# Local attention on one core: mask copies, two value tiles and the feed-forward's ScalarE steps at other places in the order

## Chip, cores, metric

The kernel runs on one core of a Trainium2 chip. The metric is the device time in microseconds of one execution, the median of several.

## What is computed

The reference runs four layers over 8 sequences of 512 tokens with 128 channels, each with a residual and a layer norm behind it: a state-space layer, a block of six local-attention and feed-forward layers, a second state-space layer, and a mixture of experts. The change lies in the second. Of one of its six layers:

```
qkv = shift_tokens(x) @ Wqkv                  # 16 heads of 64
q, k = rotary(l2norm(q) * qs), rotary(l2norm(k) * ksc)
sim = q @ k.T * 8, masked to a window of 32   # keys of this window and the one before
x = softmax(sim) @ v @ Wo + x
xn = layernorm(shift_tokens(x)) * g + bln
a, gate = split(xn @ W1 + b1)
x = (a * gelu(gate)) @ W2 + b2 + x
```

## The kernel before

Everything of the attention phase is in `local_attention_phase`. The work is 48 passes (`it`), six layers of eight sequences, and a pass has eight slots `h`, 0 to 7. Every engine runs its own `body(it, cur, prev, prev2)`, in which the order is written out by hand; the engines meet at counting semaphores. The passes overlap: in slot `h` of a pass the queries and keys of head pair `h` are projected and normed for sequence `it`, the scores of pair `h-3` are made, and pair `h-4` is turned and mixed (for small `h` these are pairs of the pass before). The layer norm and the gate of the feed-forward of pass `it-1` lie in slots 5 to 7, its up and down projections in slots 0 to 2 of the pass after. Passes 2 to 47 are a loop on each engine, passes 0, 1 and two closing ones are written out.

A slot does its attention in two halves, `f` 0 and 1, of four blocks of 64 queries. The chain of one half: the mask copy (ScalarE, `lay_mask`, L1186) writes the mask into PSUM `bank_s[f]`; `scores` (TensorE, L1006) adds the products onto it; `center` (VectorE, L1313 and L1317) takes the maximum away; `exponential` (ScalarE, L1179); `denominator` (VectorE, L1324 and L1329); `probabilities` (GpSimd, L1437). One slot later `turn` (TensorE, L1016) transposes into `bank_t`, `copy_turned` (ScalarE, L1193) copies that to `pT`, and `mix` (TensorE, L1034) multiplies with the values. There is one `bank_t`, one `bank_n` and one `bank_f`.

For the norm of queries and keys, `project` (L967, L968) fills `bank_b` and `bank_a`; `square_a` and `square_b` (ScalarE, L1157 and L1161) square them, GpSimd adds (L1411), `norm` (TensorE, L981) sums over the head into `bank_n`, and `inverse_norm` (ScalarE, Relu, Ln, Exp, L1167 to L1171) makes the factor. VectorE's `rotate` (L1299 to L1306) and GpSimd's `join` and `normalise` (L1416 to L1430) finish; SyncE's DMAs move the result to `qk`.

`bank_n` also takes the eight value tiles of a pass (`values`, L991, which ScalarE's `copy_values`, L1208, empties into `vtok`) and the second gate tile. The table `V_AT` says in which slot and at which of three places (0 ahead of the first scores, 1 behind the first mix, 2 at the slot's end) a tile is made:

```
V_AT = {0: {0: 0}, 1: {0: 1}, 2: {0: 2, 1: 3}, 4: {2: 4}, 5: {0: 5, 2: 6}, 6: {1: 7}}
```

and `norm` waits for the copy of a tile that was put into `bank_n` ahead of it:

```
early = [k for e, k in V_AT.get(h, {}).items() if e < 2]
if early:
    pe.wait_ge(v_copied.sem, v_copied.at(it, early[-1] + 1))
```

The feed-forward: `mean` (L1052, slot 5), `subtract_mean` (VectorE, L1337), `center_square` (ScalarE, L1212), `variance` (L1056, slot 6), `inverse_deviation` (ScalarE, Ln and Exp, L1216 and L1218), `scale_normed` (VectorE, L1341), `add_bias` (ScalarE, L1222, end of slot 6), which makes `at_xn`; then in slot 7 three `gate_up` matmuls (L1069) into `bank_f`, `bank_n`, `bank_f` and three `gelu` (ScalarE, L1228) between a load of the Gelu tables (L1245) and a load of the Exp and Ln tables (L1248). In slot 0 `linear_up` (L1078) makes three tiles in turn in the one `bank_f`; from the second on it waits for VectorE's `gated` (L1347), which writes `at_hid`. `down` (L1085) lies in slot 1, VectorE's `finish` (L1352) in slot 2, and the output projection of the attention (`attention_out`, L1046) in slots 2 to 4.

## Time and profile before

| what | value |
|---|---|
| median of 3 runs (lowest, highest) | 5839.54 us (5835.68, 5839.54) |
| the profiled execution | 5847.83 us |
| its span, first to last instruction | 5846.0 us |
| busy: TensorE, ScalarE, VectorE, GpSimd | 5154.8, 3889.6, 3851.1, 3964.2 us |
| attention phase, first projection to its last matmul | 654 to about 4791 us |
| one pass of its loop, mean of 45 | 85.09 us |

The span is what the profile sees of the execution; the 1.8 us beside it are start and end. A busy time counts the instructions alone. TensorE's is the sum of matmuls whose ends are modelled, so a small overlap of two is normal. In the views by time, the bracket behind an instruction is the idle time of that engine ahead of it and what ended it.

### The profile page before, as it was taken

To read this page: it belongs to the slowest core of one execution; us is meant where nothing else is said; L and a number is where in the kernel's file an instruction comes from. 1 tells how busy PE (TensorE), PEld (TensorE's weight loads), DVE (VectorE), ACT (ScalarE), POOL (GpSimd) and SP (SyncE) were. 2 spreads that over 40 slices of the span, in tenths; PEclk is the share of its full clock that TensorE was granted. 3 is DMA by queue.
4 is the path that set the end of the run, shared out by engine and by line. 5 is a ranking of instruction groups with operands and counts; after the bars stand their busy time and mean duration, and the time that the engine had idled before them with its cause. 6 is when DMAs were issued, how large, how long until landed. Compare 5 with 4: busy or idle time off the path is not lost. (4 is left out here: it accounts for less than half of the span.)

```text
span 5846.0 us, 115024 instructions
## 1 busy us (share of the span) xinstructions
PE 5154.8 (88%) x35572; PEld 2681.0 (46%) x35572; DVE 3851.1 (66%) x6603; ACT 3889.6 (67%) x6841; POOL 3964.2 (68%) x3460
## 2 busy tenths in 40 slices
PE   6777699999999999999999999999999976777699
PEld 2332355555555555555555555555555532332243
DVE  5777566666666666666666666666666644777665
ACT  5666477777777777777777777777777744666333
POOL 5778677777777777777777777777777733778500
PEclk8999899999999999999999999999999977999899
DMA  0000333343333343334333433333333310000000
GB/s 24 1 1 0 87 95 92 91 102 97 96 90 93 96 101 93 92 91 104 96 85 94 104 97 93 88 92 97 101 93 89 92 38 10 1 1 0 18 6 9
DMA packets 288612, 401.72 MB, mean 69 GB/s; under 512 B 99672, under 2 KB 107340, under 8 KB 288020
## 3 DMA queue, kind: packets, MB, share of 16 engines
q1 hardware_dynamic: 288468, 400.27, 27.2%
q14 instruction: 111, 0.91, 0.0%
q8 instruction: 33, 0.54, 0.0%
HBM read 24.72 MB, written 2.10 MB: 5 GB/s over the span
## 5 line engine op out<-in xcount | busy, mean ns | idle before, releaser
L1430 POOL TENSOR_TENSOR at_qn<-at_t,at_rn 128x512 f32<-128x512 f32 x768 | 976.5, 1292 | 722.0 <-ACT at_rn L1171 678.4
L1313 DVE TENSOR_REDUCE at_mx<-at_bank_s 128x4 f32<-128x384 f32 x768 | 425.6, 554 | 654.4 <-PE at_bank_s L1006 645.3
L1179 ACT ACTIVATE at_pr<-at_sc 128x384 f32<-128x384 f32 x768 | 397.0, 517 | 638.4 <-DVE at_sc L1317 635.9
L1006 PEld LDWEIGHTS at_bank_s<-at_qk 64*64 64x64 f32 x12288 | 541.1, 135 | 588.0 <-issue 588.0
L645 POOL TENSOR_TENSOR s_hc<-s_h,s_csb 128x512 f32<-128x512 f32 x512 | 637.3, 1269 | 233.0 <-DVE s_h L549 206.9
L1324 DVE TENSOR_REDUCE at_den<-at_pr 128x4 f32<-128x384 f32 x768 | 423.2, 551 | 513.1 <-ACT at_pr L1179 509.2
L1437 POOL TENSOR_TENSOR at_pr<-at_pr,at_rden 128x384 f32<-128x384 f32 x768 | 634.2, 826 | 183.5 <-DVE at_rden L1329 179.8
L1006 PE MATMUL at_bank_s<-at_qk 64*64 64x96 f32 x12288 | 690.3, 253 | 3.9 <-DMA at_qk<-at_qn 3.9
L1411 POOL TENSOR_TENSOR at_sq<-at_sq 128x512 f32<-128x512 f32 x384 | 487.0, 1268 | 193.7 <-ACT at_sq L1161 192.1
L1034 PE MATMUL at_bank_o<-at_pT,at_vals 96*64 96x64 f32 x12288 | 542.6, 232 | 71.3 <-ACT at_pT L1193 70.9
L262 PE MATMUL s_bank_y<-s_hc,ident 128*128 128x512 f32 x1024 | 546.4, 661 | 57.1 <-DVE s_y L507 57.1
L1016 PEld LDWEIGHTS at_bank_t<-ident,at_pr 128*96 128x96 f32 x3072 | 365.2, 128 | 434.5 <-issue 430.6
L981 PE MATMUL at_bank_n<-at_sq,at_heads 128*128 128x512 f32 x768 | 408.7, 614 | 154.1 <-ACT at_vtok L1208 140.2
L1034 PEld LDWEIGHTS at_bank_o<-at_pT,at_vals 96*64 96x64 f32 x12288 | 436.4, 141 | 169.4 <-issue 89.0
L420 ACT ACTIVATE s_bank_d<-s_delta,s_decay 128x512 f32<-128x512 f32 x512 | 346.3, 688 | 232.5 <-DVE s_h L549 218.9
L1416 POOL TENSOR_TENSOR at_t<-at_t 128x512 f32<-128x512 f32 x384 | 487.1, 1269 | 0.0
L1418 POOL TENSOR_TENSOR at_t<-at_t 128x512 f32<-128x512 f32 x384 | 486.5, 1267 | 0.0
L967 PE MATMUL at_bank_b<-at_xs,at_w_qk 128*128 128x512 f32 x768 | 456.0, 678 | 17.8 <-issue 9.6
L1016 PE MATMUL at_bank_t<-ident,at_pr 128*96 128x128 f32 x3072 | 464.0, 274 | 2.7 <-POOL at_pr L1437 2.6
L549 DVE TENSOR_TENSOR_SCAN s_h<-s_bank_d,s_dBx 128x512 f32<-128x512 f32 x384 | 447.4, 1206 | 19.9 <-ACT s_bank_d L420 19.5
L1193 ACT ACTIVATE at_pT<-at_bank_t 96x512 f32<-96x512 f32 x768 | 448.9, 585 | 5.7 <-PE at_bank_t L1016 4.2
L1317 DVE TENSOR_TENSOR at_sc<-at_bank_s,at_mx 128x384 f32<-128x384 f32 x768 | 428.2, 558 | 30.7
(189 smaller groups left out, 9739.9 us busy)
## 6 DMA issues: line engine op xcount, KB each, us to landing
at_qk<-at_qn SPq DMA_DIRECT2D x1536, 128.0 KB, 2.4
at_vals<-at_vtok SPq DMA_DIRECT2D x384, 192.0 KB, 2.5
at_vals<-at_vtok SPq DMA_DIRECT2D x384, 128.0 KB, 2.5
at_vals<-at_vtok SPq DMA_DIRECT2D x288, 64.0 KB, 2.1
at_xs<-xT SPq DMA_DIRECT2D x48, 128.0 KB, 2.3
at_w_qk<-in_at_w_qkv SPq DMA_DIRECT2D x96, 64.0 KB, 2.1
at_fs<-xT SPq DMA_DIRECT2D x48, 128.0 KB, 2.2
at_xs<-xT SPq DMA_DIRECT2D x48, 127.8 KB, 2.3
```

Of the source, the lines that this page charges most:

```text
L262: pe.matmul(bank_y[c][:, :], const["ident"][:, :], hc[:, n % RING, c, :], start=(n == 0), stop=(n == NSTATE - 1)).then_inc(hc_used.sem, 1)
L645: pool.tensor_tensor(hc[:, n % RING, c, :], h[:, n % RING, c, :], csb[:, n % RING, :], ALU.mult).then_inc(hc_ready.sem, 1)
L967: pe.matmul(bank_b[:, :], half_weights(h, 1), xs[:, :], start=True, stop=True).then_inc(rt_ready.sem, 1)
L1006: mm = pe.matmul(bank_s[f][rows, i * KB:(i + 1) * KB], qk[rows, r, u, 0, LOOK + c:LOOK + c + QB], qk[rows, r, u, 1, c:c + KB], start=False ...
L1016: mm = pe.transpose(bank_t[0:KB, i * P:(i + 1) * P], pr[:, f, i * KB:(i + 1) * KB], const["ident"][:, :])
L1034: mm = pe.matmul(bank_o[a * HD:(a + 1) * HD, k * QB:(k + 1) * QB], vals[:, k, c:c + HD], pT[:, f, i * P + a * QB:i * P + (a + 1) * QB], st ...
L1193: act.activation(pT[:, f, :], bank_t[0:KB, :], ACT.Copy).then_inc(pt_copied.sem, 1)
L1411: pool.tensor_tensor(sq[:, 0, :], sq[:, 0, :], sq[:, 1, :], ALU.add).then_inc(sqadd_ready.sem, 1)
L1416: pool.tensor_tensor(t[:, j, 0, :], t[:, j, 0, :], t[:, j, 1, :], ALU.subtract).then_inc(joined.sem, 1)
L1418: pool.tensor_tensor(t[:, j, 2, :], t[:, j, 2, :], t[:, j, 3, :], ALU.add).then_inc(joined.sem, 1)
L1430: pool.tensor_tensor(qn[:, j, half, :], t[:, j, 2 * half, :], rn[:, :], ALU.mult)\
L1437: pool.tensor_tensor(p3, p3, rden[:, f, :].unsqueeze(2).to_broadcast([P, HALF, KB]), ALU.mult)\
```

## The change

ScalarE keeps all its instructions, in another order. In every slot the first mask copy goes from behind the first exponential to behind `inverse_norm`; the second stays behind the second exponential. The second `copy_turned` of a slot goes ahead of that, and in slot 7 between the second and the third Gelu. `inverse_deviation` (slot 6) goes behind `copy_turned`, `center_square` (slot 5) ahead of the two late mask copies. Value tile 3 is made in slot 3 in place of slot 2, and value tile 7 at the first place of slot 6 in place of the second. On TensorE the third `gate_up` goes from behind the first mix of slot 7 to behind the second turn; on VectorE the first `denominator` of slot 7 goes behind the second `center`. No instruction is added or taken away.

```
@@ -683,7 +683,7 @@
     NORM_SHIFT = 2.0 ** 30
     PASSES = DEPTH * SEQS
     V_TILES = T // P
-    V_AT = {0: {0: 0}, 1: {0: 1}, 2: {0: 2, 1: 3}, 4: {2: 4}, 5: {0: 5, 2: 6}, 6: {1: 7}}
+    V_AT = {0: {0: 0}, 1: {0: 1}, 2: {0: 2}, 3: {0: 3}, 4: {2: 4}, 5: {0: 5, 2: 6}, 6: {0: 7}}
     V_MOVES = 16 * (3 * V_TILES - 1)
     QK_MOVES = 16 * 4
     with ExitStack() as ctx:
@@ -1113,8 +1113,6 @@
                     if h == 7 and e == 0:
                         gate_up(it - 1, 0, it, cur)
                         gate_up(it - 1, 1, it, cur)
-                    if h == 7 and e == 1:
-                        gate_up(it - 1, 2, it, cur)
 
             def body(it, cur, prev, prev2):
                 for h in range(SLOTS):
@@ -1132,6 +1130,8 @@
                     extra(it, h, 1, cur, prev, prev2)
                     if turned:
                         turn(it, h - 4, 1)
+                    if h == 7 and prev:
+                        gate_up(it - 1, 2, it, cur)
                     if cur:
                         norm(it, h, prev)
                     if scored:
@@ -1243,31 +1243,34 @@
                         square_b(it, h)
                     if h == 7 and prev:
                         act.preload_act_table_set(GELU_SET)
-                        for i in range(HT):
-                            gelu(it - 1, i)
+                        gelu(it - 1, 0)
+                        gelu(it - 1, 1)
+                        if turned:
+                            copy_turned(it, h - 4, 1)
+                        gelu(it - 1, 2)
                         act.preload_act_table_set(EXP_LN_SET)
                     if 0 in v:
                         copy_values(it, v[0])
                     if scored:
                         exponential(it, h - 3, 0)
+                    if 1 in v:
+                        copy_values(it, v[1])
+                    if turned and not (h == 7 and prev):
+                        copy_turned(it, h - 4, 1)
+                    if h == 6 and prev:
+                        inverse_deviation(it - 1)
+                    if cur:
+                        inverse_norm(it, h)
+                    if h == 5 and prev:
+                        center_square(it - 1)
+                    if scored:
                         if cur or h < 2:
                             lay_mask(it, h - 2, 0)
-                    if h == 6 and prev:
-                        inverse_deviation(it - 1)
-                    if 1 in v:
-                        copy_values(it, v[1])
-                    if turned:
-                        copy_turned(it, h - 4, 1)
-                    if cur:
-                        inverse_norm(it, h)
-                    if scored:
                         exponential(it, h - 3, 1)
-                        if cur or h < 2:
-                            lay_mask(it, h - 2, 1)
                     if 2 in v:
                         copy_values(it, v[2])
-                    if h == 5 and prev:
-                        center_square(it - 1)
+                    if scored and (cur or h < 2):
+                        lay_mask(it, h - 2, 1)
                     if h == 6 and prev:
                         add_bias(it - 1)
 
@@ -1371,8 +1374,11 @@
                     if prev and h == 5:
                         subtract_mean(it - 1)
                     if scored:
-                        denominator(it, h - 3, 0)
+                        if h < 7:
+                            denominator(it, h - 3, 0)
                         center(it, h - 3, 1)
+                        if h == 7:
+                            denominator(it, h - 3, 0)
                     if prev2 and h == 0:
                         gated(it - 2, 2)
                     if prev and h == 4:
```

ScalarE in slot 6 of the loop, from behind the first exponential, before (`at_pr<-at_sc` is an exponential, `at_pT` the turned copy, `at_bank_s0` and `at_bank_s1` are the first and second mask copy, `at_rn` the norm's three steps, `at_rstd` the deviation's two):

```order
L1186 ACTIVATE at_bank_s0<-at_mask 128x384
L1216 ACTIVATE at_rstd<-at_bank_f,eps 128x512
L1218 ACTIVATE at_rstd<-at_rstd 128x512
L1203 REGISTER_ALU
L1208 ACTIVATE at_vtok<-at_bank_n 128x512
L1193 ACTIVATE at_pT<-at_bank_t 96x512
L1167 ACTIVATE at_rn<-at_bank_n,at_floor 128x512
L1169 ACTIVATE at_rn<-at_rn,at_floor 128x512
L1171 ACTIVATE at_rn<-at_rn,unshift 128x512
L1179 ACTIVATE at_pr<-at_sc 128x384
L1186 ACTIVATE at_bank_s1<-at_mask 128x384
L1222 ACTIVATE at_xn<-at_xn,at_chan 128x512
```

The same place now, from the first exponential on:

```order
L1179 ACTIVATE at_pr<-at_sc 128x384
L1193 ACTIVATE at_pT<-at_bank_t 96x512
L1216 ACTIVATE at_rstd<-at_bank_f,eps 128x512
L1218 ACTIVATE at_rstd<-at_rstd 128x512
L1167 ACTIVATE at_rn<-at_bank_n,at_floor 128x512
L1169 ACTIVATE at_rn<-at_rn,at_floor 128x512
L1171 ACTIVATE at_rn<-at_rn,unshift 128x512
L1186 ACTIVATE at_bank_s0<-at_mask 128x384
L1179 ACTIVATE at_pr<-at_sc 128x384
L1186 ACTIVATE at_bank_s1<-at_mask 128x384
L1222 ACTIVATE at_xn<-at_xn,at_chan 128x512
```

The value copy is gone from between (it is now ahead of the exponential), the turned copy stands ahead of the deviation, and the first mask copy behind the norm.

ScalarE in slot 7 of the loop, from the load of the Gelu tables, before:

```order
L1245 ACT_TABLE_LOAD
L1227 ISA
L1228 ACTIVATE at_hid<-at_bank_f,at_chan 114x512
L1227 REGISTER_ALU
L1228 ACTIVATE at_hid<-at_bank_n,at_chan 114x512
L1227 REGISTER_ALU
L1228 ACTIVATE at_hid<-at_bank_f,at_chan 113x512
L1248 ACT_TABLE_LOAD
L1176 REGISTER_ALU
L1179 ACTIVATE at_pr<-at_sc 128x384
L1186 ACTIVATE at_bank_s0<-at_mask 128x384
L1193 ACTIVATE at_pT<-at_bank_t 96x512
```

And now:

```order
L1245 ACT_TABLE_LOAD
L1227 ISA
L1228 ACTIVATE at_hid<-at_bank_f,at_chan 114x512
L1227 REGISTER_ALU
L1228 ACTIVATE at_hid<-at_bank_n,at_chan 114x512
L1193 ACTIVATE at_pT<-at_bank_t 96x512
L1227 REGISTER_ALU
L1228 ACTIVATE at_hid<-at_bank_f,at_chan 113x512
L1251 ACT_TABLE_LOAD
L1176 REGISTER_ALU
L1179 ACTIVATE at_pr<-at_sc 128x384
L1167 ACTIVATE at_rn<-at_bank_n,at_floor 128x512
```

The turned copy (`at_pT`) stands ahead of the third Gelu and the second load, no longer behind the exponential and the mask copy; there are two loads as before.

TensorE in slot 6 of the loop, from the first turn to the norm, before:

```order
L1016 MATMUL at_bank_t<-ident,at_pr 96x128 x4
L1056 MATMUL at_bank_f<-at_csq,mean 128x512
L1000 REGISTER_ALU
L1006 MATMUL at_bank_s0<-at_qk 64x96 x8
L1034 MATMUL at_bank_o<-at_pT,at_vals 64x64 x8
L990 REGISTER_ALU
L991 MATMUL at_bank_n<-at_w_v,at_xs 128x512
L1016 MATMUL at_bank_t<-ident,at_pr 96x128 x4
L976 REGISTER_ALU
L981 MATMUL at_bank_n<-at_sq,at_heads 128x512
```

And now:

```order
L1016 MATMUL at_bank_t<-ident,at_pr 96x128 x4
L990 REGISTER_ALU
L991 MATMUL at_bank_n<-at_w_v,at_xs 128x512
L1056 MATMUL at_bank_f<-at_csq,mean 128x512
L1000 REGISTER_ALU
L1006 MATMUL at_bank_s0<-at_qk 64x96 x8
L1034 MATMUL at_bank_o<-at_pT,at_vals 64x64 x8
L1016 MATMUL at_bank_t<-ident,at_pr 96x128 x4
L976 REGISTER_ALU
L981 MATMUL at_bank_n<-at_sq,at_heads 128x512
```

The value matmul (`at_bank_n<-at_w_v,at_xs`) is no longer between the first mix and the second turn, but ahead of the variance and the first scores.

## Rows read from the trace of the kernel before

**Rows 1.** The page of the profile: its first line.
```profile
span 5846.0 us, 115024 instructions
```
**Rows 2.** Busy time by stretch: window, length, busy us by engine (instructions), TensorE clock, DMA.
```profile
900.00:4900.00 4000.00, 3703.58 (x30886) 2062.84 (x30886) 2570.54 (x4717) 2866.03 (x5173) 2837.09 (x2530) 0.96 0.36 91
```
**Rows 3.** Waits between 1000 and 4600 us: total, times, longest, in us.
```profile
PE at_bank_n L981 <- ACT at_vtok L1208: 125.0, 85, 1.9
PE at_bank_o L1034 <- ACT at_pT L1193: 62.6, 42, 1.5
```
**Rows 4.** TensorE in order of time: start, length, instruction [idle before <- releaser], us.
```profile
2509.57 0.69 PE L1034 MATMUL at_bank_o<-at_pT,at_vals 96*64 96x64 f32 x16 [1.49 <-ACT at_pT L1193]
...
2539.64 1.13 PE L981 MATMUL at_bank_n<-at_sq,at_heads 128*128 128x512 f32 x2 [1.08 <-ACT at_vtok L1208]
...
2572.60 1.02 PE L967 MATMUL at_bank_b<-at_xs,at_w_qk 128*128 128x512 f32 x2
...
2580.56 1.13 PE L981 MATMUL at_bank_n<-at_sq,at_heads 128*128 128x512 f32 x2 [1.86 <-ACT at_vtok L1208]
...
2586.85 1.02 PE L1069 MATMUL at_bank_f<-at_xn,at_w 128*114 128x512 f32 x2
...
2602.97 1.11 PE L1078 MATMUL at_bank_f<-at_xn,at_w 128*114 128x512 f32 x2
```
**Rows 5.** Busy time by stretch, behind the three waits (the clock is the sixth number group).
```profile
2539.60:2543.90 4.30, 4.26 (x38) 2.40 (x39) 1.57 (x3) 3.50 (x7) 1.61 (x3) 1.00 0.76 199
2580.50:2585.50 5.00, 4.94 (x36) 2.89 (x37) 2.44 (x5) 4.16 (x9) 1.73 (x2) 0.66 0.69 194
...
2594.90:2599.30 4.40, 4.16 (x21) 1.96 (x22) 2.38 (x6) 3.22 (x6) 2.83 (x3) 0.61 0.00 0
```
**Rows 6.** ScalarE in order of time: the first table load of a pass, three passes.
```profile
892.47 1.28 ACT L1245 ACT_TABLE_LOAD   x1
...
975.87 1.28 ACT L1245 ACT_TABLE_LOAD   x1
...
4721.57 1.28 ACT L1245 ACT_TABLE_LOAD   x1
```
**Rows 7.** ScalarE in order of time, slots 6 and 7 of one pass.
```profile
2577.85 0.52 ACT L1179 ACTIVATE at_pr<-at_sc 128x384 f32<-128x384 f32 x1 [1.57 <-DVE at_sc L1317]
...
2579.93 0.58 ACT L1208 ACTIVATE at_vtok<-at_bank_n 128x512 f32<-128x512 f32 x1
...
2581.72 0.69 ACT L1167 ACTIVATE at_rn<-at_bank_n,at_floor 128x512 f32<-128x512 f32 x1 [0.74 <-PE at_bank_n L981]
...
2583.95 0.53 ACT L1179 ACTIVATE at_pr<-at_sc 128x384 f32<-128x384 f32 x1
...
2584.80 0.70 ACT L1222 ACTIVATE at_xn<-at_xn,at_chan 128x512 f32<-128x512 f32 x1
...
2586.62 0.60 ACT L1157 ACTIVATE at_sq<-at_bank_a 128x512 f32<-128x512 f32 x1 [0.63 <-PE at_bank_a L968]
...
2588.20 1.28 ACT L1245 ACT_TABLE_LOAD   x1
2589.49 0.69 ACT L1228 ACTIVATE at_hid<-at_bank_f,at_chan 114x512 f32<-114x512 f32 x1
...
2591.39 0.69 ACT L1228 ACTIVATE at_hid<-at_bank_f,at_chan 113x512 f32<-113x512 f32 x1 [0.63 <-PE at_bank_f L1069]
...
2593.38 0.52 ACT L1179 ACTIVATE at_pr<-at_sc 128x384 f32<-128x384 f32 x1
```
**Rows 8.** VectorE, then TensorE, in order of time, slot 0 of an earlier pass.
```profile
985.00 0.55 DVE L1324 TENSOR_REDUCE at_den<-at_pr 128x4 f32<-128x384 f32 x1 [1.59 <-ACT at_pr L1179]
...
986.13 0.75 DVE L1299 SCALAR_TENSOR_TENSOR at_t<-at_bank_b,at_scales,at_sines 128x512 f32<-128x512 f32 x1 [0.28 <-POOL at_qn L1430]
...
988.77 0.74 DVE L1347 SCALAR_TENSOR_TENSOR at_hid<-at_bank_f,at_chan,at_hid 114x512 f32<-114x512 f32 x1
...
989.57 1.11 PE L1078 MATMUL at_bank_f<-at_xn,at_w 128*114 128x512 f32 x2 [0.51 <-DVE at_hid L1347]
```

## The prediction

> **What bounds the kernel now.** I read the page first. The span is 5846.0 us [rows 1], and 4000 us of it, from 900 to 4900, belong almost wholly to the attention phase, where TensorE is busy for 3704 us at a mean clock of 0.96, ScalarE for 2866 and GpSimd for 2837 [rows 2]. So TensorE sets the pace there, and what can be won is its waits and its slow clock. The list of waits gives two that are not small: the norm matmul behind a copy of a value tile (85 times, 125.0 us) and the mix behind a copy of turned probabilities (42 times, 62.6 us) [rows 3]. In order of time they are three a pass [rows 4]: A, the norm of slot 2, 1.08 us; B, the norm of slot 6, 1.86; C, the second mix of slot 7, 1.49. Each costs some 0.2 more than its row shows, since a matmul otherwise starts before the modelled end of the one ahead.
>
> The granted clock behind them differs: 1.00 behind A, 0.66 over 5.0 us behind B, 0.61 over 4.4 us behind C [rows 5]. These are the levels 2.4 and 1.2 GHz mixed over a stretch; what B loses by it is 0.34 x 5.0 = 1.7 us, and C 0.39 x 4.4 = 1.7. A wait of 1.08 was followed by no fall, waits of 1.49 and 1.86 were.
>
> A pass is measured from one first table load to the next: 892.47 to 4721.57 are 45 passes, so 85.09 each; one early pass (892.47 to 975.87) takes 83.40 with the same instructions [rows 6]. The difference is the clock's, so this is a term that varies by 2 us on its own.
>
> **The change part by part.** I cut the pass at three points of rows 4 and 7: the start of slot 6 (2572.60), the bias copy of the layer norm, `add_bias` (2584.80), and the second up-projection of slot 0 (2602.97). Before, the three stretches are 12.2, 18.2 and, from 85.37 for that pass, 55.0.
>
> Stretch 1, slot 6 to `add_bias`. Value tile 7 moves from behind the first mix to ahead of the variance matmul, its copy to ahead of the exponential, and the two deviation steps go behind the copy of turned probabilities. So the norm no longer waits for that copy: B goes. But the first exponential hangs on the scores through VectorE [rows 7], and these now have one more matmul ahead of them, 0.86 us by the pitch of full-clock matmuls of 512 columns (1.02 long less the overlap [rows 4]). It began 5.25 into the slot, now 6.1. From it ScalarE has a chain without a hole: exponential, turned copy and the two deviation steps, 2.1 (in the row a mask copy stands in the turned copy's place); Relu, Ln, Exp of the norm, 2.2; the first mask copy, 0.42; second exponential and mask copy, 0.85 [rows 7]. Sum 5.6, so `add_bias` starts at 6.1 + 5.6 = 11.7. Gain 0.5. TensorE now gets there sooner: it reached the gate matmul after 14.25, with 2.06 of waiting and 1.7 of slow clock in it [rows 4, 5], so 10.5 without. `add_bias` ends at 11.7 + 0.7, and the gate matmul waits about 2.0. **B comes back as a wait for the layer norm**, which before was hidden.
>
> Stretch 2, `add_bias` to the up-projection. ScalarE stays behind from here on: copy of the mix and first square 1.2 (1.82 less a wait of 0.63), turned copy, square and the switch 1.6, load to first Gelu 1.3, first to last Gelu 1.9 (the 0.63 of waiting is now filled by the turned copy), Gelu and load to the exponential 2.0, exponential 0.43, norm 2.2, mask copy 0.42, second exponential 0.54 [rows 7]. Then VectorE: denominator to rotation 1.13, rotation to gated product 2.64, product to TensorE 0.80 [rows 8]. Sum 16.1 against 18.2. C is gone, because the turned copy now stands ahead of the last Gelu, the load, the exponential and the mask copy: 2.0 + 0.43 + 0.42 = 2.8 us sooner, more than the 1.49 that the mix waited. But 16.1 is a chain that no TensorE order shortens: from gate to up TensorE needs 16.12 less 1.9 of wait C, and 1.7 of slow clock, 12.5 [rows 4, 5], and is given 15.3. So 2.8 of waits remain: some 0.7 at the first turn of slot 0, because the first denominator of slot 7 is now behind the second center, 0.2 at the third gate matmul, and 1.9 at the up-projection (0.51 in rows 8).
>
> Stretch 3, the rest. Value tile 3 moves from slot 2 to slot 3, ahead of its output projection, so wait A goes: -1.3. In slots 0 to 5 the first mask copy now lies between the norm and the second exponential; that exponential, its denominator and the next rotation are 0.42 later in every slot. Slots 3, 4 and 5 have cover, since there the turned copy waits for TensorE's own turn. Slot 2 has VectorE's last residual of the pass before ahead of its center, and there the mix waits some 0.5. Three matmuls no longer follow short ones: -0.2. The mask copies themselves end over 2 us ahead of the scores that need them: nothing. The square of the deviation moves ahead of a mask copy with the variance a slot away: nothing. On SyncE's queue value tile 7 leaves sooner and tile 3 one slot later, both a slot or more ahead of the mixes that read them: nothing. 55.0 - 1.0 = 54.0.
>
> Sum with no slow clock: 11.7 + 16.1 + 54.0 = 81.8. The new pass has two waits of about 2.0 and 1.9, longer than C, both of the size after which the clock fell. If it falls after both, fully, 1.7 + 1.7 less 0.2 that the third gate matmul's wait takes up gives 85.0. Before, the same account gives 82.8 with no slow clock (85.37 - 3.4, plus 0.8 of waits at the third gate matmul and the up-projection which it hid), so on average the clock took 85.09 - 82.8 = 2.3, about two thirds of 3.4. I take two thirds of 3.2, that is 2.1: **83.9 a pass**, 1.2 less than now. For 46 loop passes 55 us; the first two passes have waits of the same kind, and I give them 2, between 0 and 4.5. So -57: 5790.8 against the profiled execution's own 5847.8, and 5782.5 against the median of the runs, which is 8.3 below that execution. I forecast **5783 us**. What a measurement can tell from no change is 0.2%, 12 us.
>
> By the Trainium skill's page "ScalarE: Activation LUTs", section "What ACT_TABLE_LOAD costs", a switch is about 2.66 us with its drain. The trace has 2.0 from the last Gelu to the exponential, and goes in as that; by the page each of the two switches would be up to 0.7 longer and a pass 85.3.
>
> **The rivals.** First, the clock stays up: the two new waits are followed by no fall or a short one, as in the pass of 83.40. Then 81.8 to 82.5 a pass, at the low end 46 x 3.3 + 2 = 154 us less: 5686. For it: one early pass shows it. Against: the clock of 0.66 and 0.61 behind both waits over 1.4 [rows 5]. By the Trainium skill's page "TensorE: Matmul & The Clock Gate", section "HAM oscillation — how this bites in real kernels", the clock falls after pauses between bursts of matmuls that are longer than these; by that rule neither wait would cost clock and the time would be this one. The trace does not agree: it has 0.66 behind 1.86 us.
>
> Second, no change: passes settle again at the 85.3 where the later passes of this trace stand (2588.20 in rows 7 and 4721.57 in rows 6 are 25 passes of 85.33). Both waits keep their falls and a pass is 84.8 to 85.4. At 85.33: +0.24 x 46 = +11, less 2: 5849. For it: the waits are longer than C; against: 2.9 us of waits and order are really gone.
>
> Third, slower: the 0.42 by which the second exponential is late is not covered in slots 1, 3, 4 and 5 either. Its place is the second mix, which waits for the turned copy, which now stands behind the first exponential alone. It decides once the center of a slot is over 1.4 us late (0.5 until the turned copy is behind the turn, and 0.9 of scores after it). Then each of four slots loses 0.5 as slot 2 does: 83.9 + 2.0 = 85.9, +37 - 2: 5875.
>
> That the change doesn't do what it says would be a copy under the Gelu tables that needs a table load of its own: two more switches, 4 us a pass. The order of instructions has two loads a pass, as before, so I give it nothing of weight.
>
> **How the numbers follow.** Forecast, 82.5 to 84.8 a pass: 0.58. Clock stays up: 0.14. Settles at 85.3: 0.15. Slower: 0.10, and 0.03 for what I have not seen, on that side. Faster by over 0.2% are the first two, 0.72; within 0.2% is the third, 0.15; slower the rest, 0.13. The range leaves out the lower part of the second case and the upper part of the slow one: 5695 to 5852. The forecast alone would hold 5718 to 5824.
>
> **What would show it.** The norm's waits for value copies are gone from the list of waits, and the second mix of slot 7 with them. In their place stand the gate matmul waiting for `at_xn` (some 2.0 a pass) and the up-projection waiting for `at_hid` (1.9), and a turn waiting for GpSimd (0.7). ScalarE has no hole from the first exponential of slot 6 to the second of slot 7. The pass is 83 to 85, with a clock under 0.7 behind some of the two waits. Wrong would be: the two waits absent or under 1 us; a pass below 81.8; a mix waiting in slots 3 to 5.

## The result, and the profile after

The changed kernel takes 5702.32 us (median of 4 runs, 5696.81 to 5705.08) against 5839.54: a ratio of 0.9762, 95% interval 0.9745 to 0.9779. That is 137 us less where 57 were forecast. The direction was right and the time lies in the range, but the size is off by more than half. The profiled execution took 5704.14 us against 5847.83, and its span is 143.6 us shorter [rows 1].

The page's first line (the 46 instructions more than before are semaphore instructions of TensorE, one a loop pass), then busy time by stretch (columns as in [rows 2]):
```profile
span 5702.4 us, 115070 instructions
```
```profile
900.00:4900.00 4000.00, 3712.92 (x31204) 2057.09 (x31203) 2645.28 (x4851) 2960.69 (x5330) 2943.23 (x2626) 0.98 0.36 91
```
The mean clock over this stretch is 0.98 where it was 0.96, so part of the gain is the clock's. The list of waits, TensorE, 1000 to 4600:
```profile
PE at_bank_f L1069 <- ACT at_xn L1222: 76.2, 44, 1.7
PE at_bank_f L1078 <- DVE at_hid L1350: 74.0, 43, 1.7
PE at_bank_o L1034 <- ACT at_pT L1193: 10.9, 45, 0.3
PE at_bank_t L1016 <- POOL at_pr L1443: 9.5, 44, 2.2
```
The norm's waits for value copies (125.0 us [rows 3]) are gone, and of the mix's 62.6 only 10.9 are left, which belong to slot 2. In their place stand the gate matmul waiting for `at_xn` and the up-projection waiting for `at_hid`, both longer than wait C was. TensorE in order of time, one pass from slot 6 to slot 6, and the up-projection of the pass behind it:
```profile
2524.32 1.02 PE L967 MATMUL at_bank_b<-at_xs,at_w_qk 128*128 128x512 f32 x2
...
2536.72 1.08 PE L1069 MATMUL at_bank_f<-at_xn,at_w 128*114 128x512 f32 x2 [1.73 <-ACT at_xn L1222]
...
2546.23 0.64 PE L1016 MATMUL at_bank_t<-ident,at_pr 128*96 128x128 f32 x4 [0.17 <-POOL at_pr L1443]
...
2551.73 1.11 PE L1078 MATMUL at_bank_f<-at_xn,at_w 128*114 128x512 f32 x2 [1.72 <-DVE at_hid L1350]
...
2573.76 0.69 PE L1034 MATMUL at_bank_o<-at_pT,at_vals 96*64 96x64 f32 x16 [0.24 <-ACT at_pT L1193]
...
2605.71 1.02 PE L967 MATMUL at_bank_b<-at_xs,at_w_qk 128*128 128x512 f32 x2
...
2633.12 2.05 PE L1078 MATMUL at_bank_f<-at_xn,at_w 128*114 128x512 f32 x2 [1.73 <-DVE at_hid L1350]
```
The last row is the same instruction behind the same wait as at 2551.73, but it takes 2.05 instead of 1.11. The granted clock drops from 2.4 to 1.2 GHz there for a few microseconds and then comes back; I call this a fall. The clock behind these waits, by stretch (first a gate wait, then the up-projection's wait at 2551.73, then the one at 2633.12; the clock is the third number from the end):
```profile
2536.70:2541.10 4.40, 4.38 (x42) 2.51 (x42) 3.49 (x6) 4.37 (x8) 4.05 (x5) 1.00 0.29 67
2551.70:2556.10 4.40, 4.37 (x42) 2.62 (x43) 3.45 (x7) 2.91 (x5) 3.26 (x3) 1.00 0.84 196
2632.00:2636.40 4.40, 3.28 (x7) 1.83 (x8) 3.27 (x6) 1.07 (x3) 3.51 (x3) 0.62 0.79 184
```
So two waits of equal length can be followed by the full clock, or by a fall. This fall costs TensorE 0.38 x 4.4 = 1.7 us, as much as those in [rows 5]. ScalarE's first table load of a pass, four in a row, gives the pass:
```profile
1555.11 1.28 ACT L1245 ACT_TABLE_LOAD   x1
...
1636.51 1.28 ACT L1245 ACT_TABLE_LOAD   x1
...
1719.58 1.28 ACT L1245 ACT_TABLE_LOAD   x1
...
1800.97 1.28 ACT L1245 ACT_TABLE_LOAD   x1
```
They are 81.40, 83.07 and 81.39 apart. Most of the trace goes like this: two passes of 81.39, and a third with one fall, 1.68 longer. The loop's first load and its last, 46 passes later, are:
```profile
817.40 1.28 ACT L1245 ACT_TABLE_LOAD   x1
...
4586.31 1.28 ACT L1245 ACT_TABLE_LOAD   x1
```
That is a mean of 81.93. Before, the same reading, from the row below to the 4721.57 of [rows 6], gives 85.06, with 83.40 in passes without a fall. 46 x (85.06 - 81.93) = 144, which is the whole difference of the spans.
```profile
808.84 1.28 ACT L1245 ACT_TABLE_LOAD   x1
```

**Counting the falls.** To see where they come, I took for every wait of TensorE over 0.4 us between 900 and 4500 the granted clock of the 4.5 us behind it. It was either 1.00 (no fall) or under 0.75 (a fall). The table has the waits that matter; the others, of 0.4 to 1.1 us, had none. In the runs below a "wait filled" holds matmuls whose results nobody reads; they write a bank that is written anew before it is used.

| kernel | wait (length, us) | falls behind it |
|---|---|---|
| before | A (1.08) | 0 of 42 |
| before | B (1.87) | 35 of 42 |
| before | C (1.49) | 28 of 42 |
| after | gate (1.73) | 0 of 43 |
| after | up-projection (1.72) | 14 of 44 |
| e4, first mask copy back | gate (1.72), up (1.72) | 0 of 43, 11 of 44 |
| e3, value tile 7 back | gate (0.84), up (1.72) | 0 of 43, 6 of 44 |
| e6, a matmul more in slot 3 | gate (1.73), up (1.72) | 0 of 43, 8 of 44 |
| e2, turned copy back | gate (1.73), mix (1.52), up (0.9) | 0 of 44, 1 of 44, 0 of 43 |
| e9, before, a matmul more | B (1.87), C (1.49) | 23 of 42, 17 of 42 |
| e13, before, B filled | C (1.49) | 20 of 43 |
| e14, before, C filled | B (1.87) | 30 of 42 |
| e10, gate wait filled | up-projection (1.72) | 14 of 44 |
| e11, up-projection's wait filled | gate (1.73) | 0 of 44 |
| e12, shorter chain | gate (1.73) | 0 of 45 |
| e15, gate wait longer | gate (2.15) | 3 of 43 |
| e16, before, C filled, B shorter | B (1.44) | 0 of 43 |

### The profile page after: what moved, and what is told of

The parts are those of the page before. It is cut to its first block and busy times, and to the rows that moved or that the text cites. A ratio compares the mean times of both kernels' runs of the same rounds, so it can differ in the third digit from the quotient of the medians.

```text
span 5702.4 us, 115070 instructions
## 1 busy us (share of the span) xinstructions
PE 5056.8 (89%) x35572; PEld 2631.5 (46%) x35572; DVE 3809.9 (67%) x6603; ACT 3886.3 (68%) x6841; POOL 3953.8 (69%) x3460
## 5 line engine op out<-in xcount | busy, mean ns | idle before, releaser
L1436 POOL TENSOR_TENSOR at_qn<-at_t,at_rn 128x512 f32<-128x512 f32 x768 | 961.0, 1272 | 587.3 <-ACT at_rn L1171 488.8
L1006 PE MATMUL at_bank_s<-at_qk 64*64 64x96 f32 x12288 | 675.4, 249 | 1.2 <-DMA at_qk<-at_qn 1.2
L1034 PE MATMUL at_bank_o<-at_pT,at_vals 96*64 96x64 f32 x12288 | 526.9, 228 | 13.0 <-ACT at_pT L1193 12.2
L1016 PEld LDWEIGHTS at_bank_t<-ident,at_pr 128*96 128x96 f32 x3072 | 351.4, 128 | 385.9 <-issue 365.7
L1016 PE MATMUL at_bank_t<-ident,at_pr 128*96 128x128 f32 x3072 | 476.5, 278 | 15.9 <-POOL at_pr L1443 15.8
L1034 PEld LDWEIGHTS at_bank_o<-at_pT,at_vals 96*64 96x64 f32 x12288 | 422.3, 137 | 107.1 <-issue 22.2
L967 PE MATMUL at_bank_b<-at_xs,at_w_qk 128*128 128x512 f32 x768 | 406.9, 611 | 14.6 <-DMA at_w_qk<-in_at_w_qkv 8.3
```

The costliest lines, as they stand in the source:

```text
L1006: mm = pe.matmul(bank_s[f][rows, i * KB:(i + 1) * KB], qk[rows, r, u, 0, LOOK + c:LOOK + c + QB], qk[rows, r, u, 1, c:c + KB], start=False ...
L1016: mm = pe.transpose(bank_t[0:KB, i * P:(i + 1) * P], pr[:, f, i * KB:(i + 1) * KB], const["ident"][:, :])
L1034: mm = pe.matmul(bank_o[a * HD:(a + 1) * HD, k * QB:(k + 1) * QB], vals[:, k, c:c + HD], pT[:, f, i * P + a * QB:i * P + (a + 1) * QB], st ...
L1436: pool.tensor_tensor(qn[:, j, half, :], t[:, j, 2 * half, :], rn[:, :], ALU.mult)\
```

## The experiments

The theory: the waits cost what the chain says, and the rest of the gain is that fewer waits are followed by a fall of the clock. The rivals put the gain on single parts of the change, or expect falls behind every wait of that size. Each kernel was timed in rounds beside the kernel before. That one's median was 5835 to 5849 from one group of rounds to the next, so kernels of different groups are compared by their ratios to it; 0.001 is 5.8 us.

**e1 and e5: the two waits of the changed kernel filled.**
```
+ if cur:                                  # ahead of the first gate_up of slot 7
+     pe.wait_ge(lv_ready.sem, lv_ready.at(ft, 1))
+     for _ in range(2):
+         pe.matmul(bank_f[:, :], const["mean"][:, :], cosines[:, 0, :], start=True, stop=True)
+ if e == 1 and cur:                       # ahead of the second linear_up of slot 0
+     pe.wait_ge(v_copied.sem, v_copied.at(it, 1))
+     for _ in range(2):
+         pe.matmul(bank_n[:, :], const["mean"][:, :], cosines[:, 0, :], start=True, stop=True)
```
e5 has one matmul in place of two in the second filling.

> The changed kernel, with two matmuls more on TensorE in each of its two long waits (ahead of the first gate matmul of slot 7 and ahead of the second up-projection of slot 0), whose results nothing reads; 1.72 us each time, where TensorE waited 1.73 and 1.72. Theory: the slow clock in a third of the passes (83.07 against 81.39 us) is the fall behind one of these two waits; with the waits filled no pass has a fall, all are 81.4, and the time is 26 us less than the changed kernel's 5702: 5676, give or take 8. Rival: the falls come from something else than idle time there (the small waits, the number of instructions); the pattern of 81.39 and 83.07 stays, and the time is 5702, or more by what the filling matmuls delay.

> The changed kernel with two filling matmuls ahead of the first gate matmul and, other than in the first filled kernel, only one ahead of the second up-projection, which starts 0.86 into that wait and so ends with it (0.86 us each). Theory: the falls come from the two waits; without them every pass is 81.4, and the time is 46 x 0.56 = 26 us under the changed kernel's 5702: 5676, give or take 8. Rival: the mean pass is held at 81.9 whatever is done (four kernels had it), falls come elsewhere, 5702.

e1: 5719.01 (ratio 0.9786, 0.9773 to 0.9799); all passes 82.27. e5: 5682.15 (0.9719, 0.9706 to 0.9732); all passes 81.40. Busy time by stretch, e1 and then e5:
```profile
1000.00:4500.00 3500.00, 3440.26 (x29197) 1920.11 (x29196) 2355.00 (x4382) 2651.98 (x4807) 2667.51 (x2384) 1.00 0.39 98
```
```profile
1000.00:4500.00 3500.00, 3439.21 (x29413) 1920.25 (x29412) 2380.25 (x4429) 2677.81 (x4860) 2692.55 (x2408) 1.00 0.39 99
```
The clock is 1.00 in both. e1 missed its forecast of 5676, though the falls went: its second filling starts 0.86 late, since it waits for the value copy, and two matmuls then hold the up-projection some 0.9 longer than `at_hid` does: that is the 82.27. With one matmul this is gone, and e5 is within its forecast. So the changed kernel's own chain is 81.4, and its falls cost 0.9762 - 0.9719 by the ratios, that is 25 us.

**e2, e3, e4: one part of the change undone each.**
```
  act.preload_act_table_set(GELU_SET)                  e2
  gelu(it - 1, 0)
  gelu(it - 1, 1)
- if turned:
-     copy_turned(it, h - 4, 1)
  gelu(it - 1, 2)
...
- if turned and not (h == 7 and prev):
+ if turned:
      copy_turned(it, h - 4, 1)
```
```
- 6: {0: 7}}                                           e3
+ 6: {1: 7}}
```
```
  exponential(it, h - 3, 0)                            e4
+ if cur or h < 2:
+     lay_mask(it, h - 2, 0)
...
  if scored:
-     if cur or h < 2:
-         lay_mask(it, h - 2, 0)
      exponential(it, h - 3, 1)
```

> The changed kernel, with the second turned copy of slot 7 back behind the exponential. Theory: ScalarE's chain from slot 6 to the up-projection sets the end, and the copy is 0.45 more in it than between two Gelus, where it filled a wait; the mix of slot 7 waits 1.7 again, but the up-projection waits that much less, so a pass is 81.85, 21 us more in all, 5723, with up to 40 more if the clock falls oftener. Rival: the mix's wait comes on top, 1.5 to 1.7 a pass, 5775 to 5780.

> The changed kernel, with value tile 7 back behind the first mix of slot 6. Theory: wait B went because the deviation steps now stand behind the copies, not because of the tile; the norm waits 0.4 for the copy, the exponential is 0.86 sooner and the copy is 0.48 more in ScalarE's chain, so a pass is 81.0 to 81.8 and the time 5685 to 5720. Rival: the tile's place was what removed B; about 2 us a pass come back, 5790.

> The changed kernel, with the first mask copy of every slot back behind the first exponential. Theory: that copy is in ScalarE's chain at either place, and elsewhere ScalarE has time to spare; a pass stays within 0.3 of 81.39 and the time within 15 of 5702. Rival: the later mask copies carry part of the gain, because the turned copy and the norm's three steps come 0.42 sooner in each of eight slots; without them a pass is 0.5 to 3 us longer and the time 5725 to 5840.

e2: 5698.55 (0.9754, 0.9741 to 0.9768), fall-free pass 81.87. e3: 5702.56 (0.9759, 0.9746 to 0.9772), 81.68. e4: 5701.97 (0.9756, 0.9743 to 0.977), 81.50. Each part is worth something to the chain: 0.48 the turned copy among the Gelus, 0.29 the place of value tile 7, 0.11 the first mask copy. None of it shows in the time, because each version also has fewer falls (1, 6 and 11 where the changed kernel has 14). e3 and e4 are within their forecasts; e2 is below both of its own. The list of waits of e2 shows the chain's side: C is back (half of the mix's 85 waits, 1.52 each), and the up-projection's wait has shrunk to 0.9:
```profile
PE at_bank_f L1069 <- ACT at_xn L1222: 74.5, 43, 1.7
PE at_bank_o L1034 <- ACT at_pT L1193: 74.3, 85, 1.5
PE at_bank_f L1078 <- DVE at_hid L1348: 37.4, 41, 0.9
```
The mask copies are the smallest of the three. Value tile 3, the third gate matmul and the first denominator were not tried alone.

**e6 and e9: one more 512-column matmul a pass in slot 3, in the changed kernel and in the one before.** No wait changes by it; the pass gets longer by the matmul's 0.86.
```
  if h == 3:
+     if e == 1 and cur:
+         pe.wait_ge(v_copied.sem, v_copied.at(it, 4))
+         pe.matmul(bank_n[:, :], const["mean"][:, :], cosines[:, 0, :], start=True, stop=True)
      attention_out(it, 2 + e)
```
e9 waits for `guarded.at(it, 3)` in place of the value copy.

> The changed kernel with one more matmul of 512 columns a pass (0.86 to 0.95 us), in slot 3, where TensorE is the bound and nothing waits; the two long waits stay. A pass without falls is then 82.3. Theory: how often the clock falls behind a wait depends on the length of the whole pass and not on the length of the wait, since passes came to a mean of 81.9 in four kernels and to 85.33 in the kernel before; with 82.3 the 81.9 is out of reach, falls become frequent, and the mean pass is 83.5 to 85.3: 5775 to 5857. Rival: falls stay what these waits brought, one pass in three; the mean pass is 82.85 and the time 5742, give or take 8.

> The kernel before, with one more 512-column matmul a pass in slot 3, whose result nothing reads. A fall-free pass of before is 83.39 and 46 loop passes cost 46 us for each 1.0. Theory: whether a wait is followed by a fall depends on the waits alone (1.49 and 1.86, untouched here), so that falls stay at one a pass: pass 85.9 (85.06 + 0.86), the time 5880 plus or minus 10. Rival: it depends on where the waits come to lie in the run of passes too, as the after kernel's versions suggest (none to one in three at like waits); then lengthening the pass changes the number of falls, a fall-free pass is 84.25, and the time is more than 12 us away from 5880: as low as 5803 with no fall, as high as 5957 with two a pass.

e6: 5732.19 (0.9801, 0.9788 to 0.9814), fall-free pass 82.25, 8 falls where the changed kernel has 14. Neither forecast held: I had thought that the rare falls were an accident of the pass's length, but they became rarer still. e9: 5877.29 (1.0059, 1.0045 to 1.0072). By its time the first theory held (5880 within 10), but the count speaks for the rival: 40 falls in 42 passes where the kernel before has 63. The waits were the same. The time comes out near because two falls in one pass cost little more than one. Before, a loop pass with a fall behind C alone is 1.1 longer than one without, behind B alone 1.8 on average, and with both 1.94; of the 46, 26 have both there and 10 in e9. Also, 7 of e9's falls behind B lasted twice as long as the others (2 of the 63 before), such as this one:
```profile
1314.00:1322.00 8.00, 7.96 (x43) 4.52 (x44) 4.76 (x7) 5.13 (x9) 4.06 (x4) 0.57 0.76 185
```
So the length of a wait alone does not decide; the run of passes around it has a share.

**e7, e13, e14, e16: the kernel before with B and C filled, B alone, C alone, and C filled with B shorter.**
```
  if early:
+     if h == 6 and prev:                                        B (e7, e13)
+         pe.wait_ge(lv_ready.sem, lv_ready.at(it - 1, 1))
+         pe.matmul(bank_f[:, :], const["mean"][:, :], cosines[:, 0, :], start=True, stop=True)
      pe.wait_ge(v_copied.sem, v_copied.at(it, early[-1] + 1))
...
+ if h == 7 and prev and cur:                                    C (e7, e14, e16)
+     pe.wait_ge(gate_ready.sem, gate_ready.at(it - 1, HT))
+     pe.matmul(bank_f[:, :], const["mean"][:, :], cosines[:, 0, :], start=True, stop=True)
...
+ if k == 7:                                                     ahead of value tile 7 (e16)
+     pe.matmul(bank_n[:, 0:256], xs[:, a * P:(a + 1) * P], w_v[:, f * 512:f * 512 + 256], start=True, stop=True)
```

> The kernel before, unchanged in its order, with one filling matmul in wait B (behind the first deviation step, ahead of the norm of slot 6) and one in wait C (ahead of the second mix of slot 7), whose results nothing reads; each takes 0.86 of a wait of 1.86 and 1.49. Theory: most of what the change gained is the clock; the same instructions without falls take 82.8 a pass, and the time falls by 46 x 2.3 = 106 us, to 5735. Rival: the gain is the waits themselves, the clock follows what is left of the waits; at least half of the falls stay and the time is over 5785.

> The kernel before with one filling matmul in wait B alone (end of slot 6; result read by nobody); wait C of 1.49 stays. With both filled it had no falls, 83.39 a pass and 5770; with neither 85.06 a pass. If the falls hang on B: no falls, 5765 to 5775. If each wait brings falls of its own, in equal parts: 84.2 a pass, 5800 to 5815. If they hang on C alone: as before, 5835 to 5846, with a clock under 0.7 behind C.

> The kernel before with one filling matmul in wait C alone (second mix of slot 7; result read by nobody); wait B of 1.86 stays. If the falls hang on C: no falls, 5765 to 5775. If each wait brings falls of its own, in equal parts: 84.2 a pass, 5800 to 5815. If they hang on B alone: as before, 5835 to 5846, with a clock under 0.7 behind B. If a fall needs both waits: no falls here and none with B filled. Rival from the after kernel, where the wait at the end of slot 6 never brought a fall: B brings none here either, 5765 to 5775.

> e14 (C filled, B of 1.87 left, a fall behind B in 30 of 42 passes, 5830) with a matmul of 256 columns ahead of the one of value tile 7, which overwrites it: B becomes 1.44, and a fall-free pass stays 83.39. Theory length: under some 1.5 to 1.7 B brings fewer falls, none to half as many: 5770 to 5800. Rival place: B keeps its falls whatever its length between 1.44 and 1.87: 5820 to 5838.

e7: 5769.92 (0.9863, 0.9848 to 0.9879). All passes are 83.39 at a clock of 1.00: two matmuls more a pass, and 79 us less than the 5849.23 of the kernel before in the same rounds. That lies between the two expectations. The falls went as the theory said, but the pass without them is 83.39 and not 82.8, and its list of waits says why:
```profile
PE at_bank_n L984 <- ACT at_vtok L1214: 45.6, 42, 1.1
PE at_bank_f L978 <- ACT at_rstd L1222: 34.2, 42, 0.8
PE at_bank_f L1081 <- DVE at_hid L1353: 20.9, 42, 0.5
PE at_bank_f L1072 <- ACT at_hid L1234: 19.4, 42, 0.5
```
The up-projection and the third gate matmul (the last two rows) wait 0.5 each in every pass, where before they did so in 13 and 15 of 41: there a fall hid them.

e13: 5792.77 (0.9903, 0.9889 to 0.9917). e14: 5830.16 (0.9968, 0.9957 to 0.9979). By the ratios, C's falls cost 23 us against e7 and B's 61, together 84. The kernel before with both loses 80, so the two waits bring their falls largely each by itself; a fall does not need both. e14's median lies between two of its forecasts (5815 and 5835), and the rival taken over from the changed kernel, that B brings none, is out.

e16: 5771.17 (0.9876, 0.9852 to 0.9901). With B cut from 1.87 to 1.43 all falls behind it are gone, and the time is e7's, without any matmul in B's pause. The list of waits, in which A and B share the first row:
```profile
PE at_bank_n L981 <- ACT at_vtok L1213: 105.7, 84, 1.4
```
At one place, then, the length of the wait does count.

**e10, e11, e15: which wait of the changed kernel has the falls.** e10 has e5's first filling alone, e11 its second alone. e15 is e11 with one more ScalarE copy ahead of `add_bias`:
```
  if scored and (cur or h < 2):
      lay_mask(it, h - 2, 1)
+     if h == 6 and prev:
+         act.activation(csq[:, 0:HALF * KB], mask[:, 1, :], ACT.Copy)
```

> The after kernel with two filling matmuls ahead of the first gate matmul alone (their results are read by nobody); the wait of 1.72 ahead of the up-projection stays. It had one fall of 1.68 in every third pass, 81.39 without. If the falls come from the gate wait: all passes 81.39, the time 5678 to 5684, up wait still 1.7. If they come from the up-projection's wait: every third pass still 83.07, the time 5700 to 5706. In between (each wait has a share): 5685 to 5699.

> The after kernel with one filling matmul ahead of the second up-projection of slot 0 alone (result read by nobody); the wait of 1.73 ahead of the gate matmul stays. If the falls come from the up-projection's wait: all passes 81.4, the time 5678 to 5684. If they come from the gate wait: every third pass still 83.07, the time 5700 to 5706. If a fall needs both waits: no falls here and none with the gate wait filled, both 5678 to 5684.

> e11 (up-projection's wait filled, gate wait left, no falls, 81.40 a pass, 5677) with one more ScalarE copy of 0.42 ahead of the bias copy of slot 6, into a buffer that nobody reads until it is written anew: the gate wait becomes 2.15, a fall-free pass 81.82. Theory length: a wait over some 1.8 at this place brings falls as B did; then up to 1.68 a pass comes back, 5715 to 5774, with a clock under 0.7 behind the gate wait. Rival place: the gate's place brings no falls at 2.15 either, all passes 81.82: 5693 to 5700.

e10: 5699.94 (0.9758, 0.9744 to 0.9771), every third pass still at 83.0 to 83.1. e11: 5677.27 (0.9714, 0.9701 to 0.9728), all passes 81.40. So every fall of the changed kernel comes from the up-projection's wait, none from the gate wait. The stretches behind two up-projection waits of e10, 1.72 each:
```profile
2629.80:2634.20 4.40, 4.37 (x42) 2.62 (x43) 3.45 (x7) 2.91 (x5) 3.26 (x3) 1.00 0.82 189
2711.20:2715.60 4.40, 4.38 (x16) 2.18 (x18) 2.38 (x5) 1.37 (x3) 3.19 (x3) 0.61 0.84 197
```
and the list of waits and the whole stretch of e11, with the gate wait as it was:
```profile
PE at_bank_f L1069 <- ACT at_xn L1225: 74.5, 43, 1.7
```
```profile
1000.00:4500.00 3500.00, 3364.67 (x29240) 1891.80 (x29238) 2380.41 (x4429) 2678.21 (x4859) 2692.41 (x2409) 1.00 0.40 99
```
e15: 5702.08 (0.9763, 0.9739 to 0.9788). The gate wait of 2.15 brings 3 falls in 43, where at 1.73 it brought none; fall-free passes are 81.81. So the length counts at this place too, and the time lies between the two forecasts. That the falls are so few, where B had 35 in 42, does not speak for the place: fall-free passes of 81.81 and three falls give a loop mean of 81.92, the one that the changed kernel, e2, e3, e4 and e10 come to as well (see "What stays open").

**e8 and e12: a shorter chain.** The path from `add_bias` to the up-projection is a chain, so I took two links out of it. In slot 7 the first mask copy goes behind the second exponential. In slot 0 TensorE makes the second scores ahead of the norm, and the second up-projection behind the norm. e8 also has e5's filling ahead of the gate matmul, e12 has no filling.
```
  if h == 0:                                   extra
-     linear_up(it - 2, e)
+     if e != 1 or not cur:
+         linear_up(it - 2, e)
...
+ if h == 0 and scored:                        body of TensorE
+     scores(it, h - 3, 1)
  if cur:
      norm(it, h, prev)
- if scored:
+ if h == 0 and cur and prev2:
+     linear_up(it - 2, 1)
+ if h > 0 and scored:
      scores(it, h - 3, 1)
...
- if cur or h < 2:                             body of ScalarE
+ if h < 7 and (cur or h < 2):
      lay_mask(it, h - 2, 0)
  exponential(it, h - 3, 1)
+ if h == 7 and cur:
+     lay_mask(it, h - 2, 0)
```

> The changed kernel with ScalarE's chain shortened and its end put behind other work: the first mask copy of slot 7 goes behind the second exponential; in slot 0 the second scores go ahead of the norm and the second up-projection behind it; two filling matmuls stand ahead of the first gate matmul. Theory: the chain ends 0.42 sooner, and 1.25 of the 1.72 that the up-projection waited are filled by turn and scores, less up to 0.4 that the third up-projection then waits; a pass is 80.0 to 80.5 without falls and the time 5615 to 5640. Rival: the pass comes to a mean of 81.9 again by falls behind what waits are left, 5702.

> The version with the shorter chain (first mask copy of slot 7 behind the second exponential; in slot 0 the second scores ahead of the norm and the second up-projection behind it), without its two filling matmuls ahead of the first gate matmul. With them all passes were 80.10 and the time 5619. Theory: the order is worth 80.10 by itself, the gate wait of about 1.7 comes back, and falls of 1.68 come back in no more than every third pass: 5619 to 5645. Rival: the filling is what holds the clock, and without it every pass has a fall: 81.8 a pass, 5696. If the order were not what shortens the chain: 81.4 or more, 5680 or more.

e8: 5619.08 (0.9607, 0.9594 to 0.9621). e12: 5619.4 (0.9621, 0.9608 to 0.9634). Both are as the theory said. All passes are 80.10 to 80.12 in both. The list of waits and the stretch of e12:
```profile
PE at_bank_f L1069 <- ACT at_xn L1226: 76.3, 44, 1.7
PE at_bank_o L1034 <- ACT at_pT L1197: 22.8, 87, 0.3
PE at_bank_t L1016 <- POOL at_pr L1449: 7.4, 43, 0.2
```
```profile
1000.00:4500.00 3500.00, 3386.90 (x29634) 1910.71 (x29632) 2411.38 (x4499) 2711.31 (x4937) 2733.59 (x2446) 1.00 0.40 101
```
The up-projection no longer waits, and with that wait the falls went too; the gate wait stays and costs no clock. The filling is needless here. This order is 83 us below the changed kernel: 1.28 a pass of chain and 0.54 of clock, 46 x 1.82 = 84.

## Why the prediction was right in its direction and wrong in its size

**The new waits and the chain: right.** By the prediction's own three cuts, read in the timeline above and on ScalarE (next rows), slot 6 to `add_bias` is 11.54 (11.7 was forecast), `add_bias` to the up-projection 15.87 (16.1), and the rest 53.98 (54.0). Their sum is 81.39 against 81.8. The chain itself, ScalarE and then VectorE in order of time:
```profile
2530.39 0.52 ACT L1179 ACTIVATE at_pr<-at_sc 128x384 f32<-128x384 f32 x1 [1.47 <-DVE at_sc L1320]
...
2535.86 0.71 ACT L1222 ACTIVATE at_xn<-at_xn,at_chan 128x512 f32<-128x512 f32 x1
...
2541.70 0.69 ACT L1228 ACTIVATE at_hid<-at_bank_f,at_chan 113x512 f32<-113x512 f32 x1
...
2543.70 0.52 ACT L1179 ACTIVATE at_pr<-at_sc 128x384 f32<-128x384 f32 x1
...
2546.62 0.51 ACT L1179 ACTIVATE at_pr<-at_sc 128x384 f32<-128x384 f32 x1
```
```profile
2547.16 0.55 DVE L1327 TENSOR_REDUCE at_den<-at_pr 128x4 f32<-128x384 f32 x1 [1.97 <-ACT at_pr L1179]
...
2550.93 0.74 DVE L1350 SCALAR_TENSOR_TENSOR at_hid<-at_bank_f,at_chan,at_hid 114x512 f32<-114x512 f32 x1
```
As forecast, ScalarE has no hole from the first exponential of slot 6 to the second of slot 7. The gate matmul waits 1.73 (2.0 forecast), the up-projection 1.72 (1.9), the turn 0.17 (0.7) and the mix of slot 2 0.24 (0.5); no mix waits in slots 3 to 5, so the slower rival had no ground. The waits came out shorter than forecast in part by a slip: the prediction took 1.9 for wait C where its rows give 1.49 and 0.2, so that 2.6 of waits should have remained and not 2.8. From the last Gelu to the exponential it is 2.00, the value that went in.

**The clock: the step that failed.** It is "I take two thirds of 3.2, that is 2.1". For the kernel before, two thirds was a fair reading: 63 falls behind 84 waits B and C (three quarters of them). What failed was carrying this share over to other waits at other places because they were as long. The gate wait brings no fall at all, and the up-projection's one in three: the loop's mean of 81.93 lies 0.54 above 81.39, in place of 2.1. This is 1.56 of the 1.97 by which the pass came out shorter than the 83.9 forecast; the chain's 0.41 is the rest. Over 46 passes the 1.97 are 91 us, 72 of them the clock's. The forecast missed by 81 in the medians, mostly because the profiled execution of before, from which the pass was read, was 8.3 above its median, and that of the changed kernel only 1.8.

**The pass of before without falls: mis-sized too, within the sum.** "82.8 with no slow clock" measures 83.39 (e7, and the early passes [rows 6]). The prediction gave 0.8 for the waits that a fall hid, 0.3 and 0.5. They are 0.46 and 0.51 in e7, and each costs some 0.2 more than its row, as the prediction had itself said of A, B and C: 1.4. Then 85.37 - 3.4 + 1.4 = 83.4. So the gain is split otherwise than forecast: 83.39 to 81.39 by waits, 2.0 a pass or 92 us, where 1.0 was forecast; and by the clock 1.67 to 0.54, 1.1 a pass or 52 us, where 0.2 was. This split is the changed kernel's own: e2, e3 and e4 have longer passes without falls, lose less to the clock and end at the same time.

**The rivals.** The nearest is the first, "the clock stays up": 5686, against 5702 measured and 5682 in e5 where it does stay up. It had a chance of 0.14. Its row for it, the pass of 83.40, was worth more than that: it showed that passes with both old waits at full length can go without a fall. The rule that it drew on, of the Trainium skill's page "TensorE: Matmul & The Clock Gate", section "HAM oscillation — how this bites in real kernels", by which the clock falls after longer pauses than these, is borne out by the gate wait (0 of 43) and not by the up-projection's (14 of 44), nor by B and C. It would have given 92 us; 137 to 144 were measured.

The second rival, "passes settle again", had the pass wrong (85.3 against 81.9), but that passes settle is what the next paragraph shows. That 5702 lies in the stated range is luck: the range takes in a part of the first rival's case, and the forecast's own 5718 to 5824 does not hold it.

**What stays open.** The runs exclude that the length alone decides whether a wait brings a fall (the gate wait of 1.73 brought none of 132 in the changed kernel, e11 and e12, the up-projection's of 1.72 brought 14 of 44), that the place alone does (B at 1.43 and at 1.87), and that the waits need each other (e10, e13, e14). How many falls there are follows in six kernels from the pass. Without falls it is 81.39 (changed kernel, e10), 81.50 (e4), 81.69 (e3), 81.81 (e15) and 81.87 (e2); with 14, 14, 11, 6, 3 and 1 falls, behind three different waits, all six come to a loop mean of 81.89 to 81.94, and to 5699 to 5703 us. Here is the loop's first and last load in e2 and then in e15, 46 passes apart:
```profile
815.66 1.28 ACT L1245 ACT_TABLE_LOAD   x1
...
4582.49 1.28 ACT L1245 ACT_TABLE_LOAD   x1
```
```profile
815.60 1.28 ACT L1248 ACT_TABLE_LOAD   x1
...
4583.71 1.28 ACT L1248 ACT_TABLE_LOAD   x1
```
So behind a wait that can bring falls they fill the pass up to one length, and their number says little of the wait. The second mix of slot 7 shows it too: with a wait of 1.49 before it has 28 falls in 42, with one of 1.52 in e2 it has 1 in 44. The kernel before settles as well, at 85.33 in its later passes. Where a pass without falls is longer than 81.9, as in e6 (82.25), the mean does not come back to it (82.58). What parts equal waits at one place is then most likely the moment at which they come, since instructions, order and wait are the same; this is inferred, and no run moves the moment alone. Why the gate's place never brings a fall at 1.73, and why a fall behind B sometimes lasts twice as long, is not tested either.

## What to carry to other kernels

Read what a pass costs with no fall of the clock apart from what the falls cost, from the passes of one trace that have none or from a run with the pauses filled, before pricing a change: the first is a chain that could be added up within one per cent here, the second has to be counted in a trace. Waits of 1.44 and less brought no fall in these runs; from 1.49 to 2.15 the length did not tell how many there would be, so give such a term a range from none to all. And don't read a gain or a loss of a few tenths of a pass from the time alone while the clock falls: here the falls made up for it. When a change turns waits off TensorE into one chain over other engines, shorten the chain next: taking two links out of it was worth 83 us here, more than half of what the change itself gave.

## What the runs showed that I had not expected

A fall comes whole or not at all: it costs TensorE 1.7 us or, 14 times behind B (before, e9, e14), twice that (a granted clock of 0.57 over 8.0 us, where the other falls there leave 0.79). What a pass loses by one is less, 1.1, behind C and up to 2.5 behind B. Falls keep nearly a fixed order (every third pass in the changed kernel, every fourth in e4), and adding work that changes no wait makes them rarer (e6: 14 to 8; e9: 63 to 40). Matmuls that compute nothing of use made a kernel faster: 5849 to 5770 in e7, and e11 is 28 us below the changed kernel by the ratios. And three versions that undo single parts of the change, with passes 0.1 to 0.5 longer, take the same time as the whole of it within 4 us, because the falls went down as the chain went up.
